# Routed experts in 79 steps of 128 rows in place of 47 of 256, matrices loaded in consecutive rows, and one wait per piece

**Profile.** The page is one execution under the profiler, slowest core; times in us unless marked ns, Lnnn a source line. Parts: engine busy times, 40 slices in busy tenths (PEclk is TensorE's granted clock), DMA queues, the critical chain, the costliest instruction groups (busy, mean ns, idle before and its releaser), DMA issues. The chain is left out here.

```text
span 3120.7 us, 39070 instructions
## 1 busy us (share of the span) xinstructions
PE 2481.9 (80%) x13047; PEld 1965.4 (63%) x13047; DVE 1688.9 (54%) x3155; ACT 1010.2 (32%) x1652; POOL 616.5 (20%) x461
## 2 busy tenths in 40 slices
PE   2677787878759989999999906677667776669999
PEld 0455455545539989999999804555455554558887
DVE  6534454345457646666666536666566666544443
ACT  1333333333332225555555412223222322311100
POOL 3220112111212514444444331110110101000000
PEclk9877767766779999999999957887778777789999
DMA  7000000000022358888888640000000000200001
GB/s 246 12 1 4 4 4 4 1 4 4 1 91 41 52 158 244 241 237 234 244 242 237 159 133 4 1 4 4 4 0 4 4 4 1 122 0 0 0 0 54
DMA packets 146798, 219.06 MB, mean 70 GB/s; under 512 B 37793, under 2 KB 93217, under 8 KB 145466
## 3 DMA queue, kind: packets, MB, share of 16 engines
q1 hardware_dynamic: 118978, 168.18, 17.2%
q0 software_dynamic: 27712, 49.50, 8.1%
HBM read 169.33 MB, written 47.25 MB: 69 GB/s over the span
## 5 line engine op out<-in xcount | busy, mean ns | idle before, releaser
L2594 PE MATMUL d_Y<-d_mh,d_xT 128*128 128x512 f32 x1024 | 254.6, 391 | 12.9 <-DVE d_ml L2546 12.9
L1421 DVE TENSOR_TENSOR b_wl<-b_raw,b_wh 128x1472 fp32r<-128x1472 f32 x147 | 243.2, 1682 | 3.7 <-ACT b_wh L1344 3.7
L1209 POOL DMA_INDIRECT b_y_rows<-b_ysb,b_entry x94 | 175.8, 1871 | 349.4 <-ACT b_ysb L1352 334.6
L2594 PEld LDWEIGHTS d_Y<-d_mh,d_xT 128*128 128x128 f32 x1024 | 193.2, 189 | 53.5 <-issue 13.3
L648 ACT ACTIVATE a_PT<-a_ST 128x512 f32<-128x512 f32 x256 | 149.5, 600 | 235.4 <-PE a_ST L738 235.0
L1688 POOL TENSOR_TENSOR c_cen<-c_cen,c_lnw 128x512 f32<-128x512 f32 x48 | 73.7, 1536 | 673.0 <-DVE c_cen L1884 671.2
L1344 ACT ACTIVATE b_wh<-b_raw 128x1472 fp32r<-128x1472 f32 x147 | 205.3, 1435 | 1.7 <-DMA b_raw<-in_L_ffn_sd 1.6
L514 DVE TENSOR_REDUCE a_nm<-a_SM 128x2 f32<-128x512 f32 x256 | 166.3, 687 | 63.2 <-PE a_SM L732 62.5
L2550 DVE SCALAR_TENSOR_TENSOR X<-d_Y,d_gb,X 128x512 f32<-128x512 f32 x128 | 92.9, 752 | 171.9 <-PE d_Y L2594 171.8
L2109 PE MATMUL c_W<-ident,c_aug 128*128 128x128 f32 x512 | 104.2, 367 | 101.5 <-DVE c_aug L1701 88.5
L732 PE MATMUL a_SM<-a_kT,a_qT 48*128 48x256 f32 x512 | 149.6, 436 | 27.7 <-DVE a_nm L514 18.1
(11 more groups left out here) (410 smaller groups left out, 5680.9 us busy)
## 6 DMA issues: line engine op xcount, KB each, us to landing
b_raw<-in_L_ffn_wg SPq DMA_DIRECT2D x47, 704.0 KB
b_raw<-in_L_ffn_wu SPq DMA_DIRECT2D x47, 704.0 KB
b_raw<-in_L_ffn_wd SPq DMA_DIRECT2D x47, 512.0 KB
b_raw<-in_L_ffn_wd SPq DMA_DIRECT2D x47, 192.0 KB
table<-st_zeros SPq DMA_DIRECT2D x4, 2048.0 KB
d_M<-table SPq DMA_DIRECT2D x4, 2048.0 KB, 21.0
X<-in_x SPq DMA_DIRECT2D x4, 1024.0 KB, 18.4
b_xn_rows<-b_xg SPq DMA_DIRECT2D x16, 256.0 KB, 2.4
```

The source lines that it names most:

```text
L1209: eng.indirect_dma_start(out=y_rows, out_offset=bass.IndirectOffsetOnAxis(ap=entry[:, r % ENT, h, 1:2].bitcast(U32), axis=0), in_=ysb[:, v ...
L1421: eng.tensor_tensor(wl[s % 2][:, cols], raw[s % 2][:, cols], r32(wh[s % 2][:, cols]), ALU.subtract).then_inc(w_lo, 1)
L2594: m = eng.matmul(Y[t % NBANK][:, :], xT[x_][:, k, t * P:(t + 1) * P], w_[:, k, :], start=(i == 0), stop=(i == 3 * KD - 1))
```

**Timings so far.**

| what | value |
| --- | --- |
| time, median of 3 (lowest to highest) | 3124.36 us (3120.53 to 3126.61) |
| the profiled execution: time, span | 3122.41 us, 3120.7 us |
| TensorE matmul busy | 2481.9 us, 80% of the span |
| VectorE busy | 1688.9 us, 54% |
| ScalarE busy | 1010.2 us, 32% |
| GpSimd busy | 616.5 us, 20% |
| low splits (L1421) | 243.2 us, 147 of 1682 ns on average |
| high splits (L1344) | 205.3 us, 147 of 1435 ns on average |
| DMA traffic over the span | 219.06 MB, 146798 packets |
| loads of one routed step | 704 + 704 + 512 + 192 KB |
| indirect adds, from issue to landing | 94, median 5.9 us |

**Task.**

```python
def _L0_ffn_ref(hidden_states, w_gate, wg, wu, wd, sg, su, sd):
    x = hidden_states.reshape(-1, h)                 # 2048 x 512, after a layer norm
    probs = jax.nn.softmax((x @ w_gate.T).astype(jnp.float32), axis=-1)
    top_w, top_i = jax.lax.top_k(probs, K)           # K = 4 of E = 16
    routing_weight = jnp.zeros((T, E)).at[jnp.arange(T)[:, None], top_i].add(top_w)
    g = jnp.einsum('th,ehi->tei', x, wg)             # I = 352
    u = jnp.einsum('th,ehi->tei', x, wu)
    act = jax.nn.silu(g) * u
    routed = jnp.einsum('te,tei,eih->th', routing_weight, act, wd)
    shared = jax.nn.silu(x @ sg) * (x @ su) @ sd     # 704 columns, two steps of 352
    return (routed + shared).reshape(b, s, h)
```

**Modification.** A block has 128 rows, so that there are 79 routed steps of one unit each. A partition holds KD = 4 consecutive rows of the gate and up matrices and 2 of the down matrix (before: rows 128 apart), and the turns of rows and activations take their columns with the same stride. The load of each piece waits for the split of that piece, and each piece has a semaphore of its own. The entries of a step have 12 buffers in place of 6, and an indirect add waits for the one before it (before: for the two of the step before). The order of the splits in each engine's program is as it was.

```diff
-    BLOCK = 2 * P
+    BLOCK = P
     NR = (T * K + E * (BLOCK - 1)) // BLOCK
-    NU = DENSE + 2 * NR
+    NU = DENSE + NR
-    RING, ENT = 4, 6
+    RING, ENT = 4, 12
     def step_of(v):
-        return v // NT if v < DENSE else SHARED + (v - DENSE) // 2
+        return v // NT if v < DENSE else SHARED + v - DENSE
     def last_of(s):
-        return (s + 1) * NT - 1 if s < SHARED else DENSE + 2 * (s - SHARED) + 1
+        return (s + 1) * NT - 1 if s < SHARED else DENSE + s - SHARED
...
             def weights(s, g_, u_, d_):
-                r = raw[s % 2]
+
+                r, n, got = raw[s % 2], gate_width(s), raw_in[s % 2]
+                ge(eng, w_lo, 3 * (s - 2) + 1)
+                eng.dma_start(r[:, 0:KD * n].rearrange("p (k n) -> p k n", k=KD)[:, :, 0:I], g_).then_inc(got[0], 16)
+                ge(eng, w_lo, 3 * (s - 2) + 2)
+                eng.dma_start(r[:, GATE:GATE + UP].rearrange("p (k n) -> p k n", k=KD), u_).then_inc(got[1], 16)
                 ge(eng, w_lo, 3 * (s - 2) + 3)
-                eng.dma_start(r[:, 0:GATE].rearrange("p (k n) -> p k n", k=KD)[:, :, 0:I],
-                              g_).then_inc(raw_in[s % 2], 16)
-                eng.dma_start(r[:, GATE:GATE + UP].rearrange("p (k n) -> p k n", k=KD), u_).then_inc(raw_in[s % 2], 16)
                 eng.dma_start(r[:, GATE + UP:GATE + UP + 2 * D].rearrange("p (j n) -> p j n", j=2),
-                              d_[0:2 * P, :].rearrange("(j p) n -> p j n", p=P)).then_inc(raw_in[s % 2], 16)
-                eng.dma_start(r[0:TAIL, GATE + UP + 2 * D:RAW], d_[2 * P:I, :]).then_inc(raw_in[s % 2], 16)
+                              d_[0:2 * P, :].rearrange("(p j) n -> p j n", j=2)).then_inc(got[2], 16)
+                eng.dma_start(r[0:TAIL, GATE + UP + 2 * D:RAW], d_[2 * P:I, :]).then_inc(got[2], 16)
...
-                whole = lambda w3: w3[bass.ds(e, 1)].rearrange("o (k p) n -> p (o k) n", p=P)
+                whole = lambda w3: w3[bass.ds(e, 1)].rearrange("o (p k) n -> p (o k) n", k=KD)
...
             def add_rows(v):
-                r, h = (v - DENSE) // 2, (v - DENSE) % 2
+                r = v - DENSE
                 eng.wait_ge(y_free, v + 1)
-                ge(eng, y_sent[0], 16 * r)
-                ge(eng, y_sent[1], 16 * r)
+                if r:
+                    eng.wait_ge(y_sent[(r - 1) % 2], 16 * ((r - 1) // 2 + 1))
                 eng.indirect_dma_start(
...
                 for k in range(KD):
-                    m = eng.transpose(XT[:, k * P:(k + 1) * P], xg[:, v % RING, k * P:(k + 1) * P],
+                    m = eng.transpose(XT[:, k * P:(k + 1) * P], xg[:, v % RING, :].rearrange("p (n k) -> p k n", k=KD)[:, k, :],
                                       core.ident[:, :])
...
+                pairs = act[:, v % 2, 0:2 * P].rearrange("p (n j) -> p j n", j=2)
                 for j in range(J):
-                    m = eng.transpose(AT[:, j * P:(j + 1) * P], act[:, v % 2, j * P:(j + 1) * P], core.ident[:, :])
+                    m = eng.transpose(AT[:, j * P:(j + 1) * P], pairs[:, j, :] if j < 2 else act[:, v % 2, 2 * P:J * P],
+                                      core.ident[:, :])
...
             def split_high(s, i):
                 cols, n = piece(s, i)
-                if i == 0:
-                    eng.wait_ge(raw_in[s % 2], 64 * (s // 2 + 1))
+                eng.wait_ge(raw_in[s % 2][i], (32 if i == 2 else 16) * (s // 2 + 1))
```

More of the change, by code:

```diff
@@ L978, in expert_ffn @@
     NG = NT // GT
-    RING, ENT = 4, 6
-    assert sg.shape[1] == SHARED * I and 0 < TAIL <= P and K == 4 and NR <= 64
+    RING, ENT = 4, 12
+    assert sg.shape[1] == SHARED * I and 0 < TAIL <= P and K == 4 and NR <= P
     def step_of(v):
-        return v // NT if v < DENSE else SHARED + (v - DENSE) // 2
+        return v // NT if v < DENSE else SHARED + v - DENSE
     def last_of(s):
-        return (s + 1) * NT - 1 if s < SHARED else DENSE + 2 * (s - SHARED) + 1
+        return (s + 1) * NT - 1 if s < SHARED else DENSE + s - SHARED
     def split_at(s):
@@ L1014, in expert_ffn @@
         ysb = sb("ysb", [P, RING, D])
-        entry = sb("entry", [P, ENT, 2, 2])
+        entry = sb("entry", [P, ENT, 2])
         lnsc, st, lw = sb("lnsc", [P, NT, 2]), sb("st", [P, NT, 6]), sb("lw", [P, 5, NT])
@@ L1036, in expert_ffn @@
         plan = sb("plan", [P, 4])
-        plan_i = sb("plan_i", [1, 2, 64], I32)
+        plan_i = sb("plan_i", [1, 2, P], I32)
         XT = ctx.enter_context(nc.psum_tensor("b_XT", [P, 512], F32))
@@ L1046, in expert_ffn @@
         totals = R[:, GT * E:GT * E + E]
-        raw_in, xn_kept, x_in, x_got = sems("raw_in"), sems("xn_kept", RING), sems("x_in", RING), sems("x_got", RING)
+        raw_in = [sems(f"raw_in{i}_", 3) for i in range(2)]
+        xn_kept, x_in, x_got = sems("xn_kept", RING), sems("x_in", RING), sems("x_got", RING)
         w_hi, w_lo = sem("w_hi"), sem("w_lo")
@@ L1069, in piece, with gate_cols, gate_width @@
             return slice(a, b), 3 * s + i + 1
-        def gate_cols(w, k):
-            return w[:, k * GE:(k + 1) * GE]
+        def gate_cols(w, k, n):
+            return w[:, k * n:(k + 1) * n]
+        def gate_width(s):
+            return GE if s < SHARED else I
         def up_cols(w, k):
@@ L1085, in weights @@
             def weights(s, g_, u_, d_):
-                r = raw[s % 2]
+                r, n, got = raw[s % 2], gate_width(s), raw_in[s % 2]
[3 more added lines that the diff above has]
+                eng.dma_start(r[:, GATE:GATE + UP].rearrange("p (k n) -> p k n", k=KD), u_).then_inc(got[1], 16)
                 ge(eng, w_lo, 3 * (s - 2) + 3)
-                eng.dma_start(r[:, 0:GATE].rearrange("p (k n) -> p k n", k=KD)[:, :, 0:I],
-                              g_).then_inc(raw_in[s % 2], 16)
-                eng.dma_start(r[:, GATE:GATE + UP].rearrange("p (k n) -> p k n", k=KD), u_).then_inc(raw_in[s % 2], 16)
                 eng.dma_start(r[:, GATE + UP:GATE + UP + 2 * D].rearrange("p (j n) -> p j n", j=2),
-                              d_[0:2 * P, :].rearrange("(j p) n -> p j n", p=P)).then_inc(raw_in[s % 2], 16)
-                eng.dma_start(r[0:TAIL, GATE + UP + 2 * D:RAW], d_[2 * P:I, :]).then_inc(raw_in[s % 2], 16)
+                              d_[0:2 * P, :].rearrange("(p j) n -> p j n", j=2)).then_inc(got[2], 16)
+                eng.dma_start(r[0:TAIL, GATE + UP + 2 * D:RAW], d_[2 * P:I, :]).then_inc(got[2], 16)
             def shared_weights(s):
                 c = slice(s * I, (s + 1) * I)
-                weights(s, sg.rearrange("(k p) n -> p k n", p=P)[:, :, c], su.rearrange("(k p) n -> p k n", p=P)[:, :, c],
+                weights(s, sg.rearrange("(p k) n -> p k n", k=KD)[:, :, c], su.rearrange("(p k) n -> p k n", k=KD)[:, :, c],
                         sd[c, :])
@@ L1104, in routed_weights @@
                 e = eng.value_load(plan_i[0:1, 0, r:r + 1], min_val=0, max_val=E - 1)
-                whole = lambda w3: w3[bass.ds(e, 1)].rearrange("o (k p) n -> p (o k) n", p=P)
+                whole = lambda w3: w3[bass.ds(e, 1)].rearrange("o (p k) n -> p (o k) n", k=KD)
                 weights(s, whole(wg), whole(wu), wd[bass.ds(e, 1)].rearrange("o i n -> (o i) n"))
             def entries(r):
-                ge(eng, y_sent[1], 16 * (r - ENT + 1))
-                ge(eng, y_sent[0], 16 * (r - ENT + 1))
+                if r >= ENT:
+                    eng.wait_ge(y_sent[r % 2], 16 * ((r - ENT) // 2 + 1))
                 at = eng.value_load(plan_i[0:1, 1, r:r + 1], min_val=0, max_val=PADS)
-                eng.dma_start(entry[:, r % ENT, :, :], slots[bass.ds(at, BLOCK), :]
-                              .rearrange("(h p) c -> p h c", p=P)).then_inc(entry_in[r % ENT], 16)
+                eng.dma_start(entry[:, r % ENT, :], slots[bass.ds(at, BLOCK), :]).then_inc(entry_in[r % ENT], 16)
             eng.dma_start(gw[:, :], w_gate).then_inc(gw_in, 16)
@@ L1120, in _ @@
             eng.wait_ge(zero_set, 1)
-            for i in range(2):
-                eng.dma_start(xn_rows[T + i * P:T + (i + 1) * P, :], zero[:, :]).then_inc(rows_cleared, 16)
-                eng.dma_start(y_rows[T + i * P:T + (i + 1) * P, :], zero[:, :]).then_inc(rows_cleared, 16)
+            eng.dma_start(xn_rows[T:T + BLOCK, :], zero[:, :]).then_inc(rows_cleared, 16)
+            eng.dma_start(y_rows[T:T + BLOCK, :], zero[:, :]).then_inc(rows_cleared, 16)
             eng.wait_ge(empty_set, 2)
@@ L1146, in _ @@
                 for r in range(NR):
-                    if DENSE + 2 * r - 7 == u:
+                    if DENSE + r - 7 == u:
                         entries(r)
@@ L1153, in _ @@
                                   core.X[:, t - 4:t, :]).then_inc(x_sent, 16)
-            eng.wait_ge(rows_cleared, 64)
+            eng.wait_ge(rows_cleared, 32)
             eng.wait_ge(x_sent, 64)
             for h in range(2):
-                eng.wait_ge(y_sent[h], 16 * NR)
+                eng.wait_ge(y_sent[h], 16 * ((NR + 1 - h) // 2))
             for q in range(4):
```

(34 more changed lines are left out.)

**Estimate beforehand.** It took TensorE as the bound before the change, and after it a loop through VectorE and TensorE, 8.6 us plus 0.4 a unit. The sum was 3124 + 77 - 5 = 3196 us, 8 times in 10 between 3135 and 3260.

**Effect.** Slower: a run takes 1.0% more time than it did.

The changed kernel takes 3152.06 us (median of 9 runs, 3143.69 to 3163.22) where the kernel before, timed beside it, takes 3120.47 us: a ratio of 1.0101, with a 95% interval from 1.0085 to 1.0116. It is 31.6 us slower. The profiled execution took 3146.42 us, with a span of 3144.7 us.

What follows compares the result with a forecast made beforehand.

Steps and rivals of the forecast that it cites:

- The bound before the change: Routed part before the change: TensorE never idles from 1135 to 1769 us, 6.75 us a unit, 94 units 634 us.
- The loop: Routed units: up products' end, activation product, down split, next gate split, gate and up products; about 8.6 us a unit.
- the 0.2 us for handshakes: Routed units: about 0.2 us a unit for handshakes between up products' end and next gate products, within the 8.6 us.
- The other way that the forecast named: Routed units: TensorE and VectorE overlap as before; 6.9 us a unit, about 3037 us; faster by over 0.2% had chance 0.10.
- Contention and clock: Routed units: 0.4 us a unit on top of 8.6 for contention and a lower TensorE clock, making 9.0 us.
- 77 us more in the routed units: Routed units: 79 units at 9.0 us are 711 us, 77 more than the 634 before.
- 8.3 on the ground that longer consecutive runs move faster: Routed units: DMA engines need about 8.3 us a unit, longer runs bringing it nearer 6.7 than 9.8, close under 8.6.
- The upper bound of 9.8: Routed units: 2.16 MB of matrices and 0.52 MB of rows take 9.8 us at the stage's mean, 233 GB/s.
- 5 us at the start: Start of the stage: loads that wait for their own piece save about 5 us.

**Why the direction was right and the size too large.**

**The main cause.** The changed kernel is 31.6 us slower, where 72 were forecast. The change leaves fewer units (79 for 94) but splits a whole set of matrices in each. VectorE's order then closes a loop through TensorE: end of one unit's up products, activation product, low split of the down piece, low split of the next unit's gate piece, gate products, up products. It takes 8.40 us where a unit took 6.745: 79 x 8.395 = 663 us in place of 94 x 6.745 = 634, 29 us of the 31.6. That it is this loop was shown from three sides. With half of each step's matrices left unloaded the DMA traffic fell from 322 to 203 GB/s and the unit stayed at 8.40 us. With the gate and up splits ahead of the down split on top, it fell to 6.80 us, and the kernel took 3015 us. And with whole loads the same order, once two indirect adds could be under way (into two sums that were left apart), gave 7.96 us and 3111 us.

**The bound before the change.** The prediction took TensorE as the bound there, at 6.75 us a unit, and that was right; with the new load layout and the finer waits but blocks of 256 rows it stayed full from 1135 to 1769 us.

**The loop.** The prediction saw this loop, by its own steps, and put it at 8.6 us; it measured 8.43 in the steady part (8.395 over the whole stage), with TensorE idle 1.37 us a unit where 1.8 was forecast. Hardly any of the 0.2 us for handshakes was there: the down split starts at 1407.29 us in the trace, while the activation product is still recorded until 1407.37, and the gate products start about 0.05 us after the gate split ends. The other way that the forecast named, in which the loop doesn't close and a unit takes 6.9 us, did not come about (its 3037 us should have been 3124 + 545 - 634 = 3035, or 3030 with the saving at the start).

**Contention and clock, the step that failed.** On top of the loop the prediction added 0.4 us a unit for contention and a lower clock, which made 9.0. Measured, this term was nothing: the granted clock stayed at 1.00, its higher level of 2.4 GHz, through idle times of 1.4 us in every unit, and no engine waited for a load between 1300 and 1600 us. Of the forecast of 77 us more in the routed units, 79 x 0.4 = 32 us were this term, and the loop, too long by 0.2 us, was another 79 x (8.6 - 8.395) = 16 us: 77 - 32 - 16 = 29. The loop had slack in it for everything beside it, so what ran in parallel should have been compared with it, and not added to it.

**The DMA engines.** The prediction bounded their cost by 6.7 and 9.8 us a unit, and set it to 8.3 on the ground that longer consecutive runs move faster. With runs of 1408 bytes in place of 5632 the kernel took 3147.7 us, the same, and moved the same 322 GB/s; since the loop of engines set that rate, it stays open whether longer runs move faster where the DMA engines are the bound. The upper bound of 9.8, worked out from the mean rate of a stage that didn't need more, was no bound at all: its share of 0.85 at 233 GB/s didn't scale, as 322 GB/s took 1.04. What they need was seen where they did set the pace, with the splits reordered and two sums: about 342 GB/s, 7.96 us a unit. So 8.3 was near, by luck: nothing measured bears out its reason. The Trainium skill, page "DMA: Bandwidth & Descriptors", section "Specifications", gives 512 bytes as the smallest transfer that runs at line rate; both layouts lie above it, and the equal rates agree with that rule, as far as a rate set by the loop can show it. The same section gives a limit of about 358 GB/s for one core's traffic with the chip's memory, half of what two cores share. The 342 GB/s measured lie below it, but single microseconds of the same trace show up to 419 GB/s, so no run here shows it as the limit.

**The start and the end.** Loads that wait for their own piece were to save 5 us at the start, and that was too many: the first gate products came 2.7 us sooner in their stage (26.9 us after its first load in place of 29.6), of which 0.8 us was left at the first routed activation product. The end of the stage took 2.0 us more, 13.3 us from the last activation product to the reload of the rows in place of 11.3.

**What stood right behind the loop.** The forecast didn't see that the chain of indirect adds had become serial. Each now waits for the landing of the one before, at a median of 7.3 us; before the change two halves of a block, whose rows are distinct, could be under way together. In the changed kernel this fits under 8.4 us. When only the order of the splits was changed, the adds took 8.9 us from issue to landing, the gathers queued behind them on GpSimd, and the kernel took 3224 us, at 9.35 us a unit; with two adds allowed under way, 3111 us. That the loads make the adds slower is likely (6.1 us with half of the loads, 7.3 with all), but what sets the 8.9 us wasn't shown. The Trainium skill, the same page, section "Rules for kernel authors", says why the wait can't simply go: an accumulating DMA reads its target and writes it later, and a write of another DMA that lands in between is lost. No run here tried adds without the wait; the run with two target buffers kept each buffer's adds in order.

**What to carry to other kernels.**

When a tile is halved while what is loaded and prepared for it isn't, follow one engine's fixed order around the new, shorter cycle: a preparation that nobody waits for may sit in front of one that everybody waits for. Then take the longest of the loop, the DMA time and each serial chain, rather than their sum, and write down the distance to the second: here 8.4 us for the loop, with a chain of adds right behind that turned a sound reordering into a loss of 2.3% against the changed kernel (3224 for 3152 us). A rate read in a stage that isn't bound by it is no capacity.

**What the runs showed of the hardware that was not expected.**

The landing time of an indirect add of 128 rows of 2 KB differs much from kernel to kernel: a median of 5.9 us in the kernel before (233 GB/s), 6.1 with half loads (203 GB/s), 7.3 in the changed kernel (320 GB/s), and, where the loads set the pace (342 GB/s), 9.8 and 8.4 for the two sums. The mean rate doesn't tell it all. With the splits reordered alone it is 8.9 us at 290 GB/s, in bursts: the DMA engines are full for 8 us of one add, and at 15 GB/s in the microsecond in which the next one is still waiting for it. And with blocks of 256 rows, the new layout and the finer waits it is 8.3 us from 1300 to 1600 us, where the kernel before has 6.0, at 236 and 238 GB/s. What sets it stays open.

The clock: idle times of 1.4 us in every unit left it at 1.00. In the kernel with only the splits reordered, TensorE was idle 3.33 us before 1400.82, and the windows of 1 us show the clock at 0.50, its lower level of 1.2 GHz, soon after work had begun again; four gate products took 1.38 us in place of 0.80. The clock was back at 1.00 in the microsecond from 1406, after TensorE had worked without a gap since 1400.82.

```profile
1400.82 0.75 PE L1258 MATMUL b_XT<-ident,b_xg 128*128 128x128 f32 x4 [3.33 <-DMA b_xg<-b_xn_rows,b_entry]
...
1402.96 1.38 PE L1271 MATMUL b_G<-b_wh,b_xl 128*128 128x352 f32 x4
...
1411.88 0.80 PE L1271 MATMUL b_G<-b_wh,b_xl 128*128 128x352 f32 x4
```

```profile
1401.00:1402.00 1.00, 1.00 (x8) 1.00 (x9) 0.00 (x0) 0.40 (x1) 1.00 (x1) 1.00 1.00 269
...
1403.00:1404.00 1.00, 1.00 (x5) 1.00 (x5) 0.00 (x0) 0.00 (x0) 0.55 (x1) 0.50 0.99 411
...
1406.00:1407.00 1.00, 1.00 (x8) 1.00 (x7) 0.09 (x1) 1.00 (x1) 0.00 (x0) 1.00 1.12 274
```
